# Layer 0: rows that carry their place, expert results scattered back during the scan, plain loads and sums on TensorE

**Profiler page.** One profiled execution on the slowest core, in us unless ns is written; L12 is line 12 of the kernel. 1 busy time (PEld: TensorE's weight loads), 2 busy tenths in 40 slices (PEclk: granted clock), 3 DMA queues, 4 the chain that ended last, 5 costly groups with the idle time before them and its releaser, 6 DMA issues. The chain is left out here.

```text
span 1817.0 us, 31992 instructions
## 1 busy us (share of the span) xinstructions
PE 1501.5 (83%) x11121; PEld 916.0 (50%) x11122; DVE 1282.5 (71%) x2284; ACT 940.9 (52%) x1771; POOL 807.8 (44%) x827
## 2 busy tenths in 40 slices
PE   5992798898866676749899999965789999878997
PEld 5770244444422222626577776632345444556886
DVE  7624999999978798776644458968843799565335
ACT  1234577777744444245534446645554677533442
POOL 1456876666679995375312235531400000037331
PEclk9996899999987788678999999988799999869999
DMA  4322867777755442675511116505541243131223
GB/s 142 113 79 53 203 185 170 195 194 189 156 145 146 130 148 71 238 218 104 91 52 59 58 51 104 79 24 152 102 67 59 35 64 47 38 124 55 76 81 98
DMA packets 188542, 199.67 MB, mean 110 GB/s; under 512 B 23166, under 2 KB 136984, under 8 KB 188130
## 3 DMA queue, kind: packets, MB, share of 16 engines
q1 hardware_dynamic: 175514, 173.81, 38.7%
q0 software_dynamic: 12800, 23.80, 5.1%
q10 hardware_dynamic: 72, 0.03, 0.0%
HBM read 144.19 MB, written 55.13 MB: 110 GB/s over the span
## 5 line engine op out<-in xcount | busy, mean ns | idle before, releaser
L787 PE MATMUL banks<-scan_hc,ident 128*128 128x512 f32 x512 | 312.8, 705 | 101.5 <-DVE scan_hc L945 100.6
L765 POOL TENSOR_TENSOR xn_t<-scan_b_rows,scan_du 128x512 f32<-128x512 f32 x256 | 324.9, 1291 | 95.6 <-DMA scan_b_rows<-states 62.1
L938 DVE TENSOR_TENSOR_SCAN banks<-banks,xn_t 128x512 f32<-128x512 f32 x256 | 313.1, 1223 | 52.6 <-POOL xn_t L765 50.7
L2396 ACT ACTIVATE att_pr<-banks 128x768 f32<-128x768 f32 (+1 forms) x256 | 234.4, 917 | 126.9 <-PE banks L2288 71.6
L787 PEld LDWEIGHTS banks<-scan_hc,ident 128*128 128x128 f32 x512 | 90.2, 211 | 267.5 <-DVE scan_hc L945 249.6
L868 ACT ACTIVATE banks<-delta,scan_exp_centre,a_neg 128x510 f32<-128x510 f32 x256 | 198.5, 775 | 0.3
L1003 POOL DMA_INDIRECT disp<-xn_tok,places x128 | 136.7, 1068 | 115.0 <-issue 30.4
L945 DVE TENSOR_TENSOR scan_hc<-banks,scan_c_rows 128x512 f32<-128x512 f32 x256 | 177.0, 691 | 8.8
L2441 DVE TENSOR_REDUCE att_mb<-banks 128x4 f32<-128x1024 f32 x128 | 153.8, 1222 | 19.4 <-PE banks L2255 14.4
L2304 PE MATMUL banks<-att_pr,att_vx 128*32 128x256 f32 (+1 forms) x2048 | 154.8, 376 | 4.9 <-ACT att_ot L2401 3.5
L867 ACT COPY banks<-zeros 128x2 f32<-128x2 f32 x256 | 40.8, 159 | 205.0 <-DVE scan_hc L945 190.6
(11 more groups left out here) (377 smaller groups left out, 3113.6 us busy)
## 6 DMA issues: line engine op xcount, KB each, us to landing
scan_b_rows<-states SPq DMA_DIRECT2D x128, 256.0 KB, 4.8
scan_c_rows<-states SPq DMA_DIRECT2D x128, 256.0 KB, 4.0
scan_ew<-f_packed SPq DMA_DIRECT2D x12, 578.0 KB, 5.8
q_parts<-att_p_parts SPq DMA_DIRECT2D x16, 384.0 KB, 4.0
k_parts<-att_p_parts SPq DMA_DIRECT2D x16, 384.0 KB, 5.6
att_qs<-q_parts SPq DMA_DIRECT2D x64, 96.0 KB
att_ks<-k_parts SPq DMA_DIRECT2D x64, 96.0 KB
gau_ew<-f_packed SPq DMA_DIRECT2D x8, 578.0 KB
```

The costliest lines, as they stand in the source:

```text
L765: nc.gpsimd.tensor_tensor(bu[:, i % AHEAD], b_rows[:, q % HELD], du[:, b % 2, c], ALU.mult).then_inc(s.bu_made, 1)
L787: nc.tensor.matmul(g.ps[:, Y_BANK[c], :], g.ident[:], hc[:, i % RING], start=False, stop=(q % DS == DS - 1)).then_inc(s.sum_done, 1)
L938: v.tensor_tensor_scan(states, states, bu[:, i % AHEAD], 0.0, ALU.mult, ALU.add).then_inc(s.scan_done, 1)
L2396: nc.scalar.activation(pr[:, i % RING], g.ps[:, at:at + 2, 0:W], ACT.Exp, scale=scale).then_inc(s.p_ready, 1)
```

**Starting point.**

- time, median of 3 runs: 1819.28 us (1819.17 to 1820.94)
- the profiled execution: 1819.02 us, span 1817.0 us
- TensorE, busy: 1501.5 us (83%)
- VectorE, busy: 1282.5 us (71%)
- ScalarE, busy: 940.9 us (52%)
- GpSimd, busy: 807.8 us (44%)
- layer 0's first and last scan begin at: 173.9 and 714.2 us

**Task.**

```python
def _L0_ffn_ref(x, ...):
    ...
    xn = _rmsnorm(x_flat, norm_weight, EPS)
    probs = softmax(xn @ router_weight.T + router_bias)
    gate_vals, expert_idx = jax.lax.top_k(probs, TOP_K)          # TOP_K = 2, E = 16
    ...
    pos = jnp.sum(jnp.cumsum(oh, axis=0) * oh, axis=-1) - 1
    keep = pos < CAP                                             # CAP = 512
    slot = jnp.clip(pos, 0, CAP - 1)
    dispatch = zeros((E, CAP, H)).at[e_flat, slot].add(xn[tok] * keep[:, None])
    out_copy = dispatch[1:2]
    out_const = broadcast(constant_vectors)                      # 2 of them
    h = gelu(einsum('ech,efh->ecf', dispatch[4:], fc1_weight) + fc1_bias)
    out_mlp = einsum('ecf,ehf->ech', h, fc2_weight) + fc2_bias
    expert_out = concatenate([out_zero, out_copy, out_const, out_mlp])
    w = g_flat * keep
    combined = (expert_out[e_flat, slot] * w[:, None]).reshape(N, TOP_K, H).sum(axis=1)
    return combined / where(gate_sums > 0, gate_sums, 1.0)

x = x + _L0_attn_ref(xn, ...) + _L0_ffn_ref(xn, ...)             # _L0_attn_ref: the scan
```

**Patch.** Each dispatched row now carries two more numbers, the first of which is its place in a result table of 2 x 4096 rows (choice, token). The experts load the wide rows and keep four of them in flight; each expert's results are scattered by four indirect transfers to those places while the scan goes on. The table is filled with the token's own normalised row beforehand, so the copy expert needs no entry. The constant vectors are added to x by VectorE in the front, and the zero expert and dropped rows get weight zero. After the last expert the table is read by 16 plain loads of 512 rows; ScalarE weighs them in SBUF, and TensorE sums x and the two choices in PSUM. Six of the eight groups are joined so and copied to x by ScalarE; the last two are summed within the output projection. In the front the scatter goes through choice 0 and then choice 1, with a new marking of the rows between them, and its pacing waits are changed.

```diff
...
                     sp.dma_start(dst[:], t[src]).then_inc(f.scan_in, 16)
-                for i in range(2):
-                    sp.dma_start(ybuf[NEAR + i:NEAR + i + 1, :], t["f0_const"][1 - i:2 - i, :]).then_inc(s.near_in, 16)
-                sp.dma_start(ybuf[NEAR + 2:NEAR + 2 + N, :].rearrange("(t p) d -> p t d", p=P),
-                             g.xn[:]).then_inc(s.near_in, 16)
-                sp.dma_start(ybuf[NEAR + 2 + N:NEAR + 3 + N, :], g.zeros[0:1, 0:D]).then_inc(s.near_in, 16)
+                sp.dma_start(consts[:], t["f0_const"].to_broadcast([P, 2, D])).then_inc(s.b_out_in, 16)
+                for k in range(2):
+                    sp.dma_start(ybuf[k * N:(k + 1) * N, :].rearrange("(t p) d -> p t d", p=P),
+                                 g.xn[:]).then_inc(s.rows_set, 16)
...
                     sp.wait_ge(bc_out[p], NCH // 2 * 16)
-                sp.wait_ge(s.near_in, 64)
+                sp.wait_ge(s.rows_set, 32)
...
                 job.gpsimd(pool)
+                mark_choice(nc, g, s.marked, 0)
+                pool.wait_ge(s.marked, 1)
                 pool.wait_ge(s.r_placed, 1)
                 for i in range(SCATTERED_IN_FRONT):
-                    if i < SCATTERED_IN_FRONT - NCH + 1:
-                        pool.wait_ge(s.act_done, min(BATCH, 3 + 5 * i // 8))
-                    else:
-                        pool.wait_ge(s.ln_done, i - (SCATTERED_IN_FRONT - NCH))
-                    scatter(nc, pool, scattered, g.xn, disp, r, 2, range(i, i + 1))
+                    pool.wait_ge(s.act_done, min(BATCH, 3 + i // 2))
+                    for n in (2 * i, 2 * i + 1):
+                        if n == NT:
+                            pool.wait_ge(scattered, NT * 16)
+                            mark_choice(nc, g, s.marked, 1)
+                            pool.wait_ge(s.marked, 2)
+                        scatter_choice(nc, pool, scattered, disp, g, r, n)
...
+                def add_consts(j, tiles):
+                    for i in tiles:
+                        nc.vector.scalar_tensor_tensor(out=g.x[:, i, :], in0=consts[:, j, :], scalar=r.const_w[:, j, i:i + 1],
+                                                       in1=g.x[:, i, :], op0=ALU.mult,
+                                                       op1=ALU.add).then_inc(s.const_added, 1)
+
                 job.vector(dve)
-                dve.wait_ge(s.b_out_in, 16)
+                dve.wait_ge(s.b_out_in, 32)
                 nc.vector.tensor_tensor(g.x[:], g.x[:], b_out[:, None, :].to_broadcast([P, NT, D]),
                                         ALU.add).then_inc(s.biased, 1)
+                dve.wait_ge(s.biased, 1)
                 dve.wait_ge(s.delta_in, 64)
...
                 for ch in range(1, BESIDE):
+                    if ch == 3:
+                        dve.wait_ge(s.const_added, NT)
+                    add_consts((ch - 1) // 2, range((ch - 1) % 2 * NT // 2, ((ch - 1) % 2 + 1) * NT // 2))
                     give(ch - 1)
...
     PIECES = TT // P
-    RING, HELD, AHEAD = 3, 4, 6
+    RING, HELD, AHEAD, HELD_X = 3, 4, 6, 4
     NE, CT = E0 - FIRST_MLP0, CAP0 // P
...
     NGRP = NT // GRP
-    Q_GATHER = FIRST + SPACING * (NE - 1) + 11
-    Q_LAST = NQ - 3
...
+    RESULT = DOWN1 + 5
+    Q_LOAD = FIRST + SPACING * (NE - 1) + RESULT + 4
+    Q_WEIGH, EACH = Q_LOAD + 2, 3
+    JOINED = NB - 2
...
         a_neg, d_col, w_out = f.a_neg, f.d_col, f.w_out
...
-        def due(q):
-            if q < Q_GATHER:
-                return 0
-            return min(2 * NT, -(-(q - Q_GATHER + 1) * 2 * NT // (Q_LAST - 4 - Q_GATHER)))
-
-        def combined_at(q):
-            return range(due(q - 3) // (2 * GRP), due(q - 2) // (2 * GRP)) if 0 <= q < NQ else range(0)
-
-        last_groups = range(due(NQ - 3) // (2 * GRP), NGRP)
+        def weighted_at(q):
+            j, rest = divmod(q - Q_WEIGH, EACH)
+            return (j, rest) if 0 <= j < NGRP and rest < 2 else None
+
+        def joined_at(q):
+            j, rest = divmod(q - Q_WEIGH - 3, EACH)
+            return j if rest == 0 and 0 <= j < JOINED else None
...
                     if e >= 2:
-                        sp.wait_ge(s.y_ready, e - 1)
+                        sp.wait_ge(s.y_out, e - 1)
                     sp.dma_start(ew[:, e % 2], t["f0_packed"][e]).then_inc(ew_in[e % 2], 16)
                 def load_tokens(e):
-                    if e >= 2:
-                        sp.wait_ge(s.turned, e - 1)
-                    sp.dma_start(exin[:, e % 2], disp[e * CAP0:(e + 1) * CAP0, :].rearrange("(t p) d -> p t d", p=P)
-                                 ).then_inc(ex_in[e % 2], 16)
-
-                def store_result(e):
-                    sp.wait_ge(s.y_out, e + 1)
-                    sp.dma_start(ybuf[e * CAP0:(e + 1) * CAP0, :].rearrange("(t p) d -> p t d", p=P),
-                                 eyo[:]).then_inc(s.stored, 16)
+                    if e >= HELD_X:
+                        sp.wait_ge(s.stored, (e - HELD_X + 1) * CT * 16)
+                    sp.dma_start(exin[:, e % HELD_X], disp[e * CAP0:(e + 1) * CAP0, :].rearrange("(t p) d -> p t d", p=P)
+                                 ).then_inc(ex_in[e % HELD_X], 16)
+
+                def load_rows(j):
+                    if j >= SLOTS:
+                        sp.wait_ge(s.joined, j - SLOTS + 1)
+                    for k in range(2):
+                        at = k * N + j * GRP * P
+                        sp.dma_start(gb[:, j % SLOTS, k], ybuf[at:at + GRP * P, :].rearrange("(t p) d -> p t d", p=P)
+                                     ).then_inc(rows_in[j], 16)
...
                         sp.wait_ge(scattered, 2 * NT * 16)
-                        load_tokens(0)
-                        load_tokens(1)
-                    e = phase(q, TURN + 1)
+                        for e in range(HELD_X):
+                            load_tokens(e)
+                    e = phase(q, DOWN1 + 2)
                     if e is not None and e + 2 < NE:
-                        load_tokens(e + 2)
-                    e = phase(q, DOWN1 + 2)
-                    if e is not None:
-                        store_result(e)
-                        if e + 2 < NE:
-                            load_weights(e + 2)
+                        load_weights(e + 2)
+                    e = phase(q, RESULT + 4)
+                    if e is not None and e + HELD_X < NE:
+                        load_tokens(e + HELD_X)
+                    if q == Q_LOAD:
+                        sp.wait_ge(s.stored, NE * CT * 16)
+                        for j in range(SLOTS):
+                            load_rows(j)
+                    j = joined_at(q - 1)
+                    if j is not None and j + SLOTS < NGRP:
+                        load_rows(j + SLOTS)
                     if b >= 1 and n == 2:
...
-                def fetch(n):
-                    i, k = divmod(n, 2)
-                    j = i // GRP
-                    if n == 0:
-                        pool.wait_ge(s.stored, NE * 16)
-                    if n % (2 * GRP) == 0 and j >= SLOTS:
-                        for choice in range(2):
-                            pool.wait_ge(weighted[choice], j - SLOTS + 1)
-                    pool.indirect_dma_start(gb[:, j % SLOTS, k, i % GRP, :], None, ybuf,
-                                            bass.IndirectOffsetOnAxis(ap=r.rows_i[:, k, i:i + 1], axis=0),
-                                            bounds_check=ybuf.shape[0] - 1, oob_is_err=False).then_inc(gathered[j], 16)
+                def give_back(e, i):
+                    if i == 0:
+                        pool.wait_ge(s.y_out, e + 1)
+                    place = exin[:, e % HELD_X, i, ID:ID + 1].bitcast(I32)
+                    pool.indirect_dma_start(ybuf, bass.IndirectOffsetOnAxis(ap=place, axis=0), eyo[:, i, :], None,
+                                            bounds_check=ybuf.shape[0] - 1, oob_is_err=False).then_inc(s.stored, 16)
...
                     if q < NT - SCATTERED_IN_FRONT:
-                        i = SCATTERED_IN_FRONT + q
-                        scatter(nc, pool, scattered, g.xn, disp, r, 2, range(i, i + 1))
-                    for n in range(due(q - 1), due(q)):
-                        fetch(n)
+                        for m in range(2):
+                            scatter_choice(nc, pool, scattered, disp, g, r, 2 * (SCATTERED_IN_FRONT + q) + m)
+                    for i in range(CT):
+                        e = phase(q, RESULT + i)
+                        if e is not None:
+                            give_back(e, i)
...
                             pe.wait_ge(s.o_taken, b)
-                        if b == NB - 1:
-                            pe.wait_ge(s.combined, 2 * NGRP)
+                        if b >= JOINED:
+                            pe.wait_ge(s.weighted, 2 * (b + 1))
                     out = g.ps[:, BO, k * D:(k + 1) * D]
...
```

(154 more changed lines are left out.)

**Outcome.** New time over old: 0.9853, so faster.

The changed kernel takes 1792.4 us in the median of 8 runs (1786.6 to 1799.3), against 1819.2 us before; the ratio is 0.9853 (95% interval 0.9834 to 0.9873), 26.8 us less. The profiled execution took 1792.2 us, with a span of 1790.4 us.

A forecast was written before the change was run, and what follows sets the result against it. VectorE's scan and product were taken to set layer 0's pace from about 174 to 716 us. The sum was 1819.3 - 38.4 - 7 + 6 + 3 + 6 = about 1789 us, range 1775 to 1806 us.

The forecast's parts named there:

- The stretch after the last expert: Layer 0 from 500 us on: VectorE's 27.5 us idle for GpSimd's products and 10.9 us of additions both go, 38.4 us.
- The front: Before the scan section: with tighter pacing GpSimd's scatters, lasting to 162.65 us, should end before VectorE (155.3 us), giving 7 us.
- the additions of constants: In the front: 64 on VectorE in four groups of 16, 0.2 us each, 3.3 us a group, fitting a 4.6 us wait.
- Given back by the return scatters: An expert's result waits for the previous expert's four scatters: half a us for each of 11, 6 us; at worst 55 us.
- Given back by the joins and the tail: Six joins between TensorE's state sums cost 1 us each, 6 us; eight more 128-column products in the tail about 3 us.
- the ring of three buffers: At the six joins: it hides most of about 5 us of products each, leaving an estimated 1 us each.

**Why the prediction was right, and which step of it failed.**

The time of 1792.4 us lies within the range of 1775 to 1806 us and near the 1789 us forecast. The main cause is that the gathers left GpSimd. In the kernel before, GpSimd issues 64 gathers between 500 and 690 us beside its products, and VectorE's scan waits for it. With those gathers alone replaced by plain loads (of rows that aren't the tokens' own, so it measures the cost and isn't a kernel to use) the kernel before took 1789.2 us, ratio 0.9824 (0.9800 to 0.9847), and its scans took 30.0 us less.

**The stretch after the last expert: forecast 38.4 us, measured 38.3 us with the joins' small cost already in it.** The prediction added 27.5 us of VectorE's wait for GpSimd and 10.9 us of VectorE's additions. The sum held, but the two aren't independent. With only VectorE's additions cut to one column, nothing was gained (0.9997, 0.9981 to 1.0013): 8.5 us less work became 7.2 us more idle time, since GpSimd still set the pace. The sums' move pays only with the gathers gone. Then it is worth about 8 us, by two kernels that differ in more than this: 510.3 us from first to last scan with plain loads and VectorE's additions, 502.3 us in the changed kernel with a second result buffer, where nothing waits for the return scatters. No run moves the sums alone.

**The front: forecast 7 us, measured 1.4 us to the start of the scan section and 2.0 us to the first scan. This step failed.** The forecast said that GpSimd's scatter of rows to the experts, paced more tightly, would end before VectorE. It priced the additions of constants by VectorE's time alone (0.2 us each; measured 4.27 us for 16, 0.27 us each, which still fitted VectorE's wait there) and left out what they do to GpSimd. While a group of 16 runs, GpSimd's scatter doesn't get on: four scatters took 3.6 to 4.7 us instead of 0.97, 12.2 us in all; the late ones then fell beside VectorE's last operations, which cost 5.2 us more, and the last one was issued at 160.3 us. With the additions taken out it was issued at 144.7 us, the first scan came at 166.0 instead of 171.9 us, and the kernel took 1782.5 us (ratio 0.9797, 0.9765 to 0.9828); 3.2 us of that gain come from a shorter wait for the return scatters in the scan. The trace of the kernel before could have told it: a scatter of 3.28 us beside VectorE's last operations of the front. The Trainium skill, "SBUF — State Buffer", section "SBUF: two separate sides", says that VectorE and GpSimd share a port pair as an exclusive lock, held for the whole instruction by whichever starts first; on VectorE's side an operation with two SBUF inputs takes it, against a GpSimd operation that reads SBUF. The trace agrees: these additions read two tensors from SBUF, the scatter reads its places there, and a scatter beside a group lasts until 0.85 us after it, while one beside VectorE's operations on PSUM lasts 0.97 us. The trace shows when the scatter is held up, not the lock itself, and the hold lasts for the group of sixteen operations, not for one of 0.27 us.

The same step overlooked a second cost, the larger fill of the result table. Two transfers of 2 MB ahead of the gate stores make ScalarE wait 8.1 us once. VectorE ends the front 2.5 us later than before, and 2.0 us of that go back to this wait: ScalarE's first seven gate operations take 30.3 us instead of 28.2 us, and 28.2 us again with the fills started later. What the front would gain without the fills stays open, as the later fills held up a store of state rows instead (9.4 us).

**Given back by the return scatters: forecast 6 us, measured 8.4 us.** The mechanism was right, an expert's result waiting for the scatters of the one before; the size wasn't spread as forecast, half a us for each of 11: only five waits occurred, 1.7 us in the mean and up to 4.9 us. With two result buffers the kernel took 1781.3 us (0.9763, 0.9732 to 0.9795), and first to last scan fell from 510.5 to 502.3 us. In other traces of this study that keep the one buffer, the wait was 5.2, 11.0 and 13.6 us, and first to last scan took 507.3, 512.4 and 515.2 us: each within 1 us of 502.3 us plus its wait. Why the wait differs so between traces is open.

**Given back by the joins and the tail: forecast 6 and 3 us, measured about 1 and 1.8 us.** The six joins are the sums that moved to TensorE between the scan's own products. One took 2.9 us there (17.4 us for six), not the 5 us of the forecast, and the ring of three buffers hid them almost wholly; VectorE waited 1.2 us for ScalarE there. The 3 us for the tail came without a row to work it out from; with the extra products of the last projection the tail grew from 9.3 to 11.1 us.

So the total came out near the forecast partly by luck: two misses cancelled. The front gave 5.0 us less than forecast, and the stretch after the last expert, joins included, gave 5.9 us more (38.3 us against 38.4 less the 6 us for the joins); the return scatters cost 2.4 us more, the tail 1.2 us less. That makes 30.1 us in layer 0 against 30.4 us forecast. The forecast also took for granted that the rest of the program would take as long as before; it took 3.5 us longer in the profiled execution, for a reason that no run shows, and so the kernel gained 26.8 us.

**What to carry to other kernels.**

Before adding up savings on two engines, ask which of them sets the pace in that stretch: work taken from the one that waits buys nothing until the other is relieved. Price an operation that is moved to another engine by whom it holds up there as well, here GpSimd's scatters beside VectorE's additions from SBUF and small stores behind a large fill; the trace before the change can already show such a pair side by side. Where results leave by scatters that another engine starts, a second result buffer can take their wait off the path, here 8 us.

**What the runs showed of the hardware that I had not expected.**

The front, where it ends with GpSimd's indirect scatter, is slower to hand over: GpSimd's first instruction of the next section came 5.5 us after the last scatter's end in all six traces where it ended last (5.49 to 5.52 us), but 0.9 us after VectorE's last operation in both traces where the scatters had ended 14 us before it. What GpSimd does in those 5.5 us no row shows.

Sixteen short VectorE operations in a row held up a scatter until the end of the row, 3.6 to 4.7 us, not for one operation of 0.27 us; GpSimd didn't get in between them. In three of the four groups a scatter that started within 0.1 us of the group's start still went through in 0.97 to 1.16 us, and the next one was held.
